# The order of the prologue of a two-layer conditioned linear-attention kernel is rewritten, engine by engine

**Profiler page.** The page is one execution under the profiler, slowest core; times in us unless marked ns, Lnnn a source line. Parts: engine busy times, 40 slices in busy tenths (PEclk is TensorE's granted clock), DMA queues, the critical chain, the costliest instruction groups (busy, mean ns, idle before and its releaser), DMA issues.

```text
span 1715.3 us, 28971 instructions
## 1 busy us (share of the span) xinstructions
PE 1587.9 (93%) x9441; PEld 800.3 (47%) x9441; DVE 1376.2 (80%) x2549; ACT 805.5 (47%) x1382; POOL 1067.9 (62%) x1090
## 2 busy tenths in 40 slices
PE   6669999999999999999999999999999999999995
PEld 2234445544454444454444455444444554444453
DVE  5768886878878778988889877878888888888874
ACT  2534554435444355455555544444554544445541
POOL 2446765655556656667766766766676666666752
PEclk9879999999999999999999999999999999999997
DMA  7526676756766566666676666766656666666543
GB/s 221 144 67 142 145 162 164 171 124 145 181 144 150 122 129 141 142 147 143 142 163 131 140 146 155 151 148 145 146 136 142 147 152 153 147 136 164 106 94 103
DMA packets 598609, 245.67 MB, mean 143 GB/s; under 512 B 544775, under 2 KB 552983, under 8 KB 598509
## 3 DMA queue, kind: packets, MB, share of 16 engines
q1 hardware_dynamic: 590652, 232.89, 60.3%
q10 hardware_dynamic: 7856, 11.54, 2.1%
HBM read 76.44 MB, written 33.69 MB: 64 GB/s over the span
## 4 chain that ended last, share of the span: by engine, by line
PE 62%; DVE 16%; issue 8%; POOL 5%; DMA 5%; SPq 2%; ACT 1%; DVEq 0%; POOLq 0%; ACTq 0%
PE ps L1336 51%; PE ps L1381 4%; PE ps L1398 4%; DVE yh L966 3%; DVE Vs L1022 2%; DVE yh L1018 2%; DVE khl L1026 2%; DVE qf L991 1%; DMA xT<-xh 1%; POOL xh L392 1%; DVE rq L1001 1%; POOL xr L392 1%; DMA x_mid<-xr 1%; POOL qf L392 1%; PE ps L1308 1%
## 5 line engine op out<-in xcount | busy, mean ns | idle before, releaser
L1336 PE MATMUL ps<-wsp,xT 128*128 128x512 f16 x3072 | 683.3, 380 | 40.0 <-DVE Vs L1022 40.0
L1336 PEld LDWEIGHTS ps<-wsp,xT 128*128 128x128 f16 x3072 | 295.5, 98 | 402.6 <-DVE Vs L1022 61.0
L1336 PE MATMUL ps<-xT,wsp 128*128 128x512 f16 x1536 | 357.3, 383 | 0.6 <-DVE wsp L853 0.6
L1336 PE MATMUL ps<-wsp,hT 128*128 128x512 f16 x1536 | 339.5, 381 | 11.2 <-DMA hT<-hhl 11.2
L392 POOL TENSOR_TENSOR xr<-xin,bo 128x512 f32<-128x512 f32 x128 | 174.6, 1394 | 191.8 <-DMA x_mid<-xr 83.7
L595 ACT ACTIVATE kf<-kf,nkmax 128x512 f32<-128x512 f32 x128 | 91.9, 718 | 346.0 <-DVE nkmax L942 345.6
L1336 PEld LDWEIGHTS ps<-wsp,hT 128*128 128x128 f16 x1536 | 151.0, 98 | 194.4 <-DMA hT<-hhl 11.4
L392 POOL TENSOR_TENSOR qhl<-qf,qhl 128x512 f16<-128x512 f32 x128 | 167.3, 1307 | 105.0 <-ACT qhl L640 105.0
L1336 PEld LDWEIGHTS ps<-xT,wsp 128*128 128x128 f16 x1536 | 147.8, 99 | 164.0 <-issue 7.3
L392 POOL TENSOR_TENSOR xh<-xh 128x512 f16<-128x512 f32 x128 | 155.8, 1217 | 97.7 <-ACT xh L587 97.7
L392 POOL TENSOR_TENSOR hhl<-yh,hhl 128x512 f16<-128x512 f32 x128 | 154.2, 1207 | 72.4 <-ACT hhl L616 72.4
(11 more groups left out here) (133 smaller groups left out, 2006.8 us busy)
## 6 DMA issues: line engine op xcount, KB each, us to landing
xin<-in_x SPq DMA_DIRECT2D x16, 1024.0 KB, 5.4
gb<-film_rows SPq DMA_DIRECT2D x32, 512.0 KB, 4.6
x_mid<-xr SPq DMA_DIRECT2D x64, 256.0 KB, 5.0
xin<-x_mid SPq DMA_DIRECT2D x16, 1024.0 KB, 5.5
out<-xr SPq DMA_DIRECT2D x64, 256.0 KB, 4.5
madd<-in_mask_BxS_ik SPq DMA_DIRECT2D x16, 256.0 KB, 3.5
wsp<-in_L_cond_W_emb ACTq DMA_DIRECT2D x4, 1024.0 KB, 6.2
madd<-in_mask_BxSx_fk SPq DMA_DIRECT2D x16, 256.0 KB, 3.5
```

Of the source, the lines that this page charges most:

```text
L1336: last = mm(ps[:, into, :], stationary(a, k), moving(b, k), start=(n == 0), stop=(n == 11))
```

**Starting point.**

| | us |
|---|---|
| median of three executions | 1717.63 (1713.29 to 1720.05) |
| the profiled execution: its time | 1717.0 |
| its span | 1715.3 |
| TensorE busy in the span | 1587.9 (93%) |
| VectorE busy | 1376.2 (80%) |
| GpSimd busy | 1067.9 (62%) |
| ScalarE busy | 805.5 (47%) |

**Computes.**

```python
def layer(x, emb, mask):                # layer 0: 16 heads, layer 1: 8 heads
    xn = layernorm(x) * norm_scale + norm_bias
    q, k, v = xn @ Wq + bq, xn @ Wk + bk, xn @ Wv + bv     # 512 x 512 each
    k, v = masked(k), masked(v)
    q = softmax(q, over the features of a head)
    k = softmax(k, over the tokens)
    y = q @ (k.T @ v)                                      # per head
    scale, shift = split(silu(emb) @ film_W + film_b)      # 16 x 1024 @ 1024 x 1024
    h = layernorm(y) * fs + fb
    return x + silu(h * (1 + scale) + shift) @ Wo + bo
```

**Change tried.**

- Transfers: x, its mask and the key weight go first; the query and value weights are issued behind them on the sync engine's queue; film quarters 0 and 1 stand ahead of x of unit 1, and the output bias ahead of film quarter 2.
- The first unit's normalised x has four slots (two borrowed from the buffers of the queries and keys) in place of two, so its third and fourth tile wait for no transpose.
- The bound of a key, query or value weight is taken from the raw weight (on ScalarE for key and query, on VectorE for value) and multiplied by the norm's scale; the largest entry of the bias row is added in `weight_scale`. The bound no longer waits for `weight_shift`.
- `weight_lo` follows the high halves chunk by chunk (`act_part`).
- VectorE, ScalarE, GpSimd and TensorE each get an order of their own for step 0: on TensorE the film product's first half comes before the queries, the bound of the output weight and the second half come before the values, and the film bound comes last. GpSimd's low half of the output weight stands between the third query's norm and its low half. The last film vectors are worked out between the value tiles.

In the hunks of the step's order on each engine only the lines of the new order are shown; the old order is in the kernel above.

```diff
+        def x_full(w, t):
+            return qf[:, t - 2, :] if t >= 2 and not reused(w, 1) else xh[:, t % 2, :]
+
+        def x_parts(w, t):
+            return khl[:, t - 2] if t >= 2 and not reused(w, 1) else xhl[t % 2]
...
+            sp.dma_start(brow[0][WK], vec[0]["bk"].rearrange("(a n) -> a n", a=1)).then_inc(s_bck, 16)
             sp.dma_start(xin[0][:, :, :], x_rows[0]).then_inc(s_x, 16)
+            sp.dma_start(madd[:, :].bitcast(I32), mask0[0:1, :].to_broadcast((P, T))).then_inc(s_mask, 16)
             sp.dma_start(gb[0:B, :, :].rearrange("p a n -> p (a n)"), cond).then_inc(s_small, 16)
             sp.dma_start(vtmp[0:B, 0, :].bitcast(I32), mask0).then_inc(s_small, 16)
             sp.dma_start(vtmp[0:B, 1, :], mask1).then_inc(s_small, 16)
-            for m, name in enumerate(("bk", "bq", "bv")):
+            for m, name in ((WQ, "bq"), (WV, "bv")):
                 sp.dma_start(brow[0][m], vec[0][name].rearrange("(a n) -> a n", a=1)).then_inc(s_bc, 16)
-            sp.dma_start(madd[:, :].bitcast(I32), mask0[0:1, :].to_broadcast((P, T))).then_inc(s_mask, 16)
+            for m in (WQ, WV):
+                sp.dma_start(raw(m), w[0][m].rearrange("(k p) n -> p k n", p=P)).then_inc(s_w[0][m], 16)
...
             for t in range(NT):
                 x_move(0, t, 0)
+            load_film(0)
+            load_film(1)
             sp.dma_start(xin[1][:, :, :], x_rows[1]).then_inc(s_x, 16)
-            for q in range(3):
-                load_film(q)
+            sp.dma_start(bo[:, :], vec[0]["bo"].rearrange("(a n) -> a n", a=1).to_broadcast((P, D))).then_inc(s_bo, 16)
+            load_film(2)
             sp.dma_start(raw(WO), w[0][WO].rearrange("(k p) n -> p k n", p=P)).then_inc(s_w[0][WO], 16)
-            sp.dma_start(bo[:, :], vec[0]["bo"].rearrange("(a n) -> a n", a=1).to_broadcast((P, D))).then_inc(s_bo, 16)
             sp.wait_ge(pe_pro, 2)
...
+                if Bu is None:
+                    x_lo(1, 0)
+                    x_lo(1, 1)
+                    pool.wait_ge(dve_prep, 1)
+                    pool.tensor_copy(vms[:, :], tab[0][:, 0, 0:4]).then_inc(pool_vm, 1)
+                    query_norm(0)
+                    x_lo(1, 2)
+                    query_lo(0)
+                    query_norm(1)
+                    x_lo(1, 3)
+                    query_lo(1)
+                    query_norm(2)
+                    also("query2")
+                    query_lo(2)
+                    query_norm(3)
+                    query_lo(3)
+                    mask_add(1, 0)
+                    return
...
+            mask_add(0, 0)
             x_std(0)
             for t in range(NT):
                 x_lo(0, t)
-            mask_add(0, 0)
...
             def weight_abs(m):
-                if m < WO:
-                    act.wait_ge(dve_shift, m + 1)
-                else:
-                    act.wait_ge(s_w[0][m], 16)
-                act.wait_ge(dve_spread, 1 if m == WQ else 3)
+                act.wait_ge(s_w[0][m], 16)
                 for k in range(NC):
-                    last = nc.scalar.activation(wsp[0][:, m, LO, k, :], wraw(0, m)[:, k, :], ACT.Abs, accum_out=kam[:, 1, k:k + 1])
+                    last = nc.scalar.activation(wsp[0][:, m, LO, k, :], wraw(0, m)[:, k, :], ACT.Abs, accum_out=kam[:, m, k:k + 1])
                 last.then_inc(act_abs, 1)
...
             def x_norm(w, side, t):
                 if t == 0:
                     act.wait_ge(pool_xnb, w + 1)
-                if t >= 2 or reused(w, 1):
+                if reused(w, 1):
                     act.wait_ge(pool_xlo, 4 * w + t - 1)
-                nc.scalar.activation(xh[:, t % 2, :], xin[side][:, t, :], ACT.Identity, bias=xnb[:, 1, t:t + 1],
+                nc.scalar.activation(x_full(w, t), xin[side][:, t, :], ACT.Identity, bias=xnb[:, 1, t:t + 1],
                                      scale=xr_std[:, t:t + 1]).then_inc(act_xn, 1)
 
             def x_hi(w, t):
-                if t >= 2:
-                    act.wait_ge(s_xt[t - 2], 16 * w + 16)
-                elif reused(w, 1):
-                    act.wait_ge(s_xt[t + 2], 16 * w)
+                if reused(w, 1):
+                    act.wait_ge(s_xt[(t + 2) % NT], 16 * w + 16 * (t // 2))
                 act.wait_ge(act_xn, 4 * w + t + 1)
-                nc.scalar.activation(xhl[t % 2][:, HI, :], xh[:, t % 2, :], ACT.Copy).then_inc(act_xhi, 1)
+                nc.scalar.activation(x_parts(w, t)[:, HI, :], x_full(w, t), ACT.Copy).then_inc(act_xhi, 1)
...
                 if Bu is None:
                     key_exp(0)
+                    split_weight(0, WQ)
                     key_exp(1)
                     key_exp(2)
+                    key_exp(3)
+                    split_weight(0, WV)
+                    k_hi(0)
+                    k_hi(1)
+                    weight_abs(WO)
                     x_next(0)
+                    query_exp(0)
                     x_next(1)
+                    query_exp(1)
                     x_next(2)
                     q_hi(0)
                     query_exp(2)
+                    x_next(3)
                     q_hi(1)
                     query_exp(3)
+                    split_weight(0, WO)
                     v_hi(0)
...
-            for m in (WK, WQ, WV):
-                load_weight(0, m)
+            load_weight(0, WK)
+            weight_abs(WK)
...
+            weight_abs(WQ)
...
+            def row_bound(m):
+
+                if m == WV:
+                    dve.wait_ge(s_w[0][m], 16)
+                    link(nc.vector.tensor_reduce(kam[:, m, :], wraw(0, m), AX.X, ALU.max, apply_absolute_value=True))
+                else:
+                    dve.wait_ge(act_abs, (WK, WQ, WO).index(m) + 1)
+                if m < WO:
+                    g = cols[:, G:G + NC]
+                    link(tt(kam[:, m, :], kam[:, m, :], g, ALU.mult))
+                    link(stt(kam[:, m, :], kam[:, m, :], -1.0, kam[:, m, :], ALU.mult, ALU.max))
+
             def weight_scale(L, m):
 
                 largest(L, m)
+                if L == 0 and m < WO:
+                    link(nc.vector.tensor_reduce(c1(L, TMP + 5), ps[:, BIAS_BANK[L][m], :], AX.X, ALU.max, apply_absolute_value=True))
+                    link(stt(c1(L, AR + m), c1(L, TMP + 5), 1.0 / (SHIFT * D), c1(L, AR + m), ALU.mult, ALU.add))
                 power(L, c1(L, AR + m), m)
...
+                    if L == 0 and k < NC - 1:
+                        dve.wait_ge(act_part, 3 * m + k + 1)
+                    else:
+                        dve.wait_ge(act_whi, 4 * L + m + 1)
...
                     key_max(0)
+                    row_bound(WV)
+                    weight_scale(0, WQ)
+                    query_constants(0)
+                    spread_max(0, WV)
+                    weight_lo(0, WQ)
                     key_max(1)
+                    weight_shift(0, WV)
                     key_max(2)
+                    key_max(3)
+                    weight_scale(0, WV)
+                    value_constants(0)
+                    key_sum()
+                    for t in range(NT):
+                        x_stats(1, 1, t)
                     x_mean(1)
+                    weight_lo(0, WV)
                     query_max(0)
                     query_shift(0)
                     k_lo(0)
                     query_after(1)
                     k_lo(1)
+                    row_bound(WO)
+                    spread_max(0, WO)
                     query_after(2)
                     query_after(3)
+                    weight_scale(0, WO)
                     query_total(3)
                     query_part(3)
                     query_factor(3)
+                    film_read(0, 0)
+                    film_read(0, 1)
                     v_lo(0)
                     k_lo(2)
+                    film_rows_first(0)
                     v_lo(1)
+                    film_rows_second(0)
+                    spread_max(0, FILM)
+                    v_lo(2)
+                    k_lo(3)
                     all_masked(1, 1)
                     v_lo(3)
+                    film_scale(0)
+                    output_constant(0)
...
             x_mean(0)
+            all_masked(0, 0)
+            row_bound(WK)
+            spread_max(0, WK)
             condition()
             weight_shift(0, WK)
-            weight_bound(0, WK)
             weight_scale(0, WK)
             weight_lo(0, WK)
             key_constants(0)
             dve.wait_ge(dve_keys, 1)
-            all_masked(0, 0)
             embedding()
-
-            def query_scale():
-                weight_bound(0, WQ)
-
-            def query_constant():
-                weight_scale(0, WQ)
-                query_constants(0)
-
-            def value_shift():
-                weight_lo(0, WQ)
-                weight_shift(0, WV)
-
-            def value_scale():
-                weight_scale(0, WV)
-                value_constants(0)
-
-            def value_low():
-                weight_lo(0, WV)
```

(134 more changed lines are left out.)

3 lines of the change are left out of this document (removed).

**Predicted.** TensorE's waits in the first 113 us were taken as the bound, with TensorE full in fixed order from step 1. Gains of 8 + 9 + 8 less 6 us for new waits gave 19 us, so 1698.5 us, range 1690 to 1709.

**Outcome.** The kernel now needs 1.2% less time.

The changed kernel takes 1694.81 us, the median of four executions (1693.9 to 1696.12), against 1716.61 us (1713.29 to 1720.05) for the kernel before: a ratio of 0.9877 [0.9861, 0.9893], 21.8 us less. The profiled execution took 1693.93 us, its span is 1692.2 us.

A forecast was written before the change was run, and what follows sets the result against it.

The forecast's parts named there:

- a gain at the start of step 1 arrives at the end nearly whole: Step 1 and later: they stand in fixed order on a full TensorE, so what step 1's start gains should reach the end.
- the first keys would start near 26 us: Prologue: first keys near 26 us instead of 33.82, with 4 to 5 us for x and 3 for slots; 8 us gained.
- the wait for the film bound would fall: Step 0, before step 1: 13.74 us should shrink to about 6, as the vectors run beside the values; 8 us gained.
- the wait for the output weight's bound would fall: Step 0, before the values: 11.30 us should shrink to about 2; 9 us gained.
- the first of the two reasons: Step 0: film work placed in front shortens TensorE's wait for the output weight's bound, beside the bound coming earlier.
- new waits of the queries, the values and the first attention: VectorE has nearly the same work in a shorter stretch; third query, values and first attention can be held; 6 us lost.
- the three terms: The forecast gains: 8 us from the start, 9 from the output weight's bound, 8 from the film bound.
- The danger: Step 0: if the output weight's split came late, first attention and film rows would start some 4 us later: 1722 us.

**Why the prediction was right.**

The time fell by 21.8 us, from 1716.6 to 1694.8 us (ratio 0.9877 [0.9861, 0.9893]); 19 us had been forecast. The main cause: TensorE, on which all steps stand in a fixed order, waits 22.3 us less before and early in step 1 (21.5 us where it was 43.8), above all for two bounds: 4.3 us in place of 13.7 for that of the film rows, 2.5 in place of 11.3 for that of the output weight. Step 1's first keys start 23.5 us earlier. Two thirds of the gain come from the new order of step 0 and one third from the start: with the new start (transfers, slots, the key weight's bound) and the old step 0 the kernel took 1709.5 us, 7.5 us less than before.

- That a gain at the start of step 1 arrives at the end nearly whole: right. The first thirteen attentions start 22.2 to 25.4 us earlier, the span is 23.1 us shorter.
- That the first keys would start near 26 us instead of 33.8, 4 to 5 us by x and 3 us by the slots: right, they start at 25.8. With the query and value weights put back beside x, its statistics start 4.1 us later and the first keys 4.4 us (1699.3 us in all); with two slots put back the first keys start 2.9 us later (1701.6 us); with the key weight's bound put back behind its shift, 1.3 us later, and the 1696.3 us that this kernel took can't be told from the changed one's. Not foreseen was the mask of x, now added on GpSimd ahead of the norm: it lands so late that the norm starts 0.9 us after its inputs are ready (13.40 against 12.54 us).
- That the wait for the film bound would fall from 13.7 to about 6 us as its vectors are worked out between the values: right, 4.3 us. With only these vectors put back behind the values the wait is 14.7 us and the kernel takes 1703.5 us, 8.6 us more. VectorE has the same work in either order, but between the values it had room: in the kernel before it was busy for 2.16 of the 10 us from 90 to 100 us, in which the values were made, and waited 5.6 us for the next mask ahead of these vectors.
- That the wait for the output weight's bound would fall from 11.3 to about 2 us, as film work is placed in front and the bound comes earlier: right in size, 2.5 us, but the first of the two reasons is wrong. The second half of the film product stood ahead of this wait in the kernel before too, and the change puts it behind. What moved is the bound: VectorE writes its diagonal at 64.1 us in place of 85.9. The bound's own early place is only a part of that. With it alone put back late, and the second half of the film product ahead again, the diagonal comes at 73.8 us and the wait is 3.4 us; the rest belongs to other parts of the order, most likely to the value weight, whose preparation stood just ahead of this bound on VectorE and is now done before the queries; that was not tried alone. In the same run step 1's first keys start 4.6 us later all the same: the split of the output weight on ScalarE starts 4.6 us later and holds back the first value. Its median is 5.0 us above the changed kernel's, but its four times (1693.9 to 1703.9 us) reach down to the changed kernel's, so what the early bound saves is shown in the timeline and not in the time.
- That new waits of the queries, the values and the first attention take 6 us back: wrong in kind and too large. One such wait came ahead of step 1, 1.0 us for a query, and one of 1.7 us inside step 1, for which the profile shows no cause. Of the 26.3 us that the three terms brought (8.0 + 8.8 + 9.4, rounded) step 1's first keys kept 23.5, so 2.7 us were given back, and the largest item is not a wait but work: the value weight's bias row, 4.7 us of TensorE, which stood ahead of the first keys and is now behind them; it was not in the sum, nor was a wait of 2.9 us for the query weight's bound that is now gone. That the forecast fell 3 us short is mostly this term. The bias row might have stayed in front: the value weight had landed by 17.0 us, and TensorE was idle from 21.4 to 25.8 us, waiting for x; this was not tried.
- The danger that GpSimd's low half of the output weight, now ahead of the last queries and the next mask, makes VectorE wait: it did not come. The split of that weight came early too, GpSimd was done with it by 82.2 us and with the mask at 89.7, and VectorE asked for the mask at 90.2: half a microsecond of slack. With the output weight's bound put back late, and its split 4.6 us later, GpSimd was done with the mask at 94.4 us and VectorE asked for it at 94.8: no wait either, since the first value was late too. The film vectors and the first attention did start 4.6 and 4.8 us later, but by ScalarE's order and not by GpSimd's.

Putting back the film vectors and the output bound, one at a time, moves step 1's first keys by 9.5 and 4.6 us; the order of step 0 as a whole moves them by 16.5 us (106.1 us with only the new start, 89.6 with all). If the parts add, 2.4 us remain, which were not taken apart.

**What to carry to other kernels.**

A start-up phase costs what the bounding engine waits in it, and the chain of small steps ahead of each of its waits shows what to move: work of another engine that belongs to the next stage (here the film vectors) goes into the gaps in which that engine waits. An early start alone doesn't shorten waits that a fixed order on another engine makes: with the first keys 7.7 us earlier and the old order behind them, the two largest waits stayed at 10.2 and 13.8 us (11.3 and 13.7 before). When an operation is moved ahead, look at what stands behind it on every engine: the early output bound brought step 1 forward by 4.6 us, although TensorE's wait for it was short in either place (2.5 and 3.4 us).

**What the runs showed of the hardware.**

In these traces VectorE's instructions that read two tiles from SBUF take about twice as long when they begin while GpSimd works. In the timeline of the kernel before, of two such products of film rows the first runs while GpSimd is idle and the second begins 0.13 us before GpSimd's 6.23 us of subtractions, which start at 104.52 us; a sum of the same shape begins after that:

```profile
103.67 0.68 DVE L890 TENSOR_TENSOR th<-gb,th 16x512 f32<-16x512 f32 x1
104.39 0.68 DVE L891 TENSOR_TENSOR th<-gb,th 16x512 f32<-16x512 f32 x1
...
105.00 1.63 DVE L892 TENSOR_TENSOR th<-th,gb 16x512 f32<-16x512 f32 x1
```

In the changed kernel the first product runs beside GpSimd's subtractions, and takes 1.50 us; beside them too, a value's low half, with one input from PSUM, takes the 0.75 us that it takes in the kernel before:

```profile
77.71 0.75 DVE L1065 SCALAR_TENSOR_TENSOR Vs<-ps,vms,Vs 128x512 f16<-128x512 f32 x1 [2.74 <-ACT Vs L655]
...
79.71 1.50 DVE L926 TENSOR_TENSOR th<-gb,th 16x512 f32<-16x512 f32 x1
```

The Trainium skill, "SBUF — State Buffer", section "Who interferes with whom", states that a VectorE instruction with two SBUF inputs contends with a GpSimd instruction that reads SBUF; the traces agree, 0.68 against 1.50 to 1.63 us. So the film vectors were not cheaper in their new place, only better placed: their six products and sums took 7.6 us there and 7.7 us before. An instruction with one tile as input was slowed as well: the diagonal of a bound, 128x128 from 128x128 in float32, took 0.28 us at 85.93 us of the kernel before, with GpSimd idle, and 1.03 us at 64.06 us of the changed kernel, beside GpSimd, on the way to TensorE's wait of 2.48 us.

Transfers on different queues delay one another: x lands 11.06 us after its issue beside three weights in the kernel before, and in the changed kernel, beside the key weight, VectorE starts on it 6.87 us after its issue at 2.51 us. With the query and value weights alone put back on the other queue it is 10.79 us. The Trainium skill, "Trainium Kernel Development and Optimization", section "Key Constraints", states that the transfers of all queues run on the same 16 engines and interleave; the traces agree.

In the changed kernel the first twelve matmuls of the keys took 5.28 us; a later group of twelve took 2.75 us, at a granted clock of 1.00 (36 to 44 us). TensorE had been idle for 4.37 us before the first, and the granted clock in 25 to 28 us was 0.50, that is 1.2 of 2.4 GHz (columns: stretch, its length, busy time and instructions of PE, PEld, DVE, ACT and POOL, granted clock, DMA share, GB/s):

```profile
25.00:28.00 3.00, 2.20 (x6) 0.86 (x7) 2.30 (x11) 1.99 (x8) 0.00 (x0) 0.50 0.93 311
```
